# A graph layer's first stage and its mixing stage: bf16 parts made in another stage by another engine, and normalisation statistics in batches of seven tiles

### What is the reference?

```python
xn = layernorm(x)                                  # 6250 x 256
h = (xn @ W.T).reshape(n, 8, 32)
alpha = sum(h[src]*a_src) + sum(h[dst]*a_dst) + sum(relu(edge_attr @ edge_W.T + edge_b) * h[dst])
attn = softmax of leaky_relu(alpha) over the edges of one dst
gnn = segment_sum(h[src] * attn, dst) + bias
mix = expansion attention of second order (q, k, v = xn @ Wqkv.T + bqkv), projected by Wproj
x1 = x + gnn + mix
out = x1 + mixture_of_8_experts(layernorm(x1))
```

### What was edited?

1. In the first stage, the statistics are turned into deviations batch by batch: `variance(b)` and `settle(b)` for 7 tiles each. The loop over tiles starts when two batches are there, and the other 35 tiles are measured inside it, one in each turn. SP loads two batches of x, then the weights, then the rest.
2. The parts of the node tables leave the first stage, with their DMAs. In the mixing stage SP loads each tile of `src_rows` again (`load_hs`), DVE does all four steps (`parted`), and SP stores (`store_parts`).
3. The edge features' parts leave the first stage too. In the mixing stage POOL gathers them (`features`), DVE rounds and subtracts (`split`), and SP, not POOL, stores them.
4. Buffers of the mixing stage (`xr`, `rows`, `hs`, `rest`) lie in `x_all`, which is free by then.
5. In the first stage the work between the tiles comes four turns later (`relative` at turn 10 for 6, `breaks` at 18 for 14, and so on).

```diff
@@ stage_start, SP
-                for b in range(NX):
+                def load_x(b):
                     sp.dma_start(x_all[:, b * XB:(b + 1) * XB, :], ins["x"][:, b * XB:(b + 1) * XB, :]).then_inc(x_in[b], 16)
+                load_x(0)
+                load_x(1)
...
+                load_x(2)
...
+                for b in range(3, NX):
+                    load_x(b)
...
-                    if i >= LAG:
-                        d = i - LAG
-                        sp.wait_ge(part2, d + 1)
-                        for b in range(2):
-                            sp.dma_start(scr["dst_parts"][2 * d + b].rearrange("c n w -> n c w"), parts[b * WN:(b + 1) * WN, d % RP]).then_inc(d_stored[d % RP], 16)
@@ stage_start, ACT
-                act.wait_ge(var_made, 1)
-                A.activation(t1[:], var[:], ACT.Sqrt).then_inc(std_made, 1)
+                def root(b):
+                    act.wait_ge(var_made, b + 1)
+                    A.activation(t1[:, batch(b)], var[:, batch(b)], ACT.Sqrt, bias=eps[:, 0:1]).then_inc(std_made, 1)
...
-                        first_part(i)
-                    if i > 1:
-                        second_part(i - 2)
@@ stage_start, DVE
+                def variance(b):
+                    q = batch(b)
+                    dve.wait_ge(stats_made, (b + 1) * XB)
+                    V.tensor_tensor(t0[:, q], stats[:, q, 1], stats[:, q, 4], ALU.subtract)
+                    V.tensor_tensor(t2[:, q], stats[:, q, 2], stats[:, q, 5], ALU.add)
+                    link(V.tensor_tensor(total[:, q], stats[:, q, 1], stats[:, q, 4], ALU.add))
+                    link(V.scalar_tensor_tensor(out=t0[:, q], in0=t0[:, q], scalar=0.25, in1=t0[:, q], op0=ALU.mult, op1=ALU.mult))
+                    V.scalar_tensor_tensor(out=var[:, q], in0=t2[:, q], scalar=1.0 / C, in1=t0[:, q], op0=ALU.mult, op1=ALU.add).then_inc(var_made, 1)
+                def settle(b):
+                    q = batch(b)
+                    dve.wait_ge(std_made, b + 1)
+                    link(V.reciprocal(keep["rstd"][:, q], t1[:, q]))
+                    link(V.scalar_tensor_tensor(out=keep["nmr"][:, q], in0=total[:, q], scalar=-0.5, in1=keep["rstd"][:, q], op0=ALU.mult, op1=ALU.mult))
...
                 for i in range(NT + 4):
-                    if i + R - 1 < NT:
-                        normalise(i + R - 1)
-                    if 1 <= i <= NT:
-                        middle(i - 1)
-                    if i >= 4:
-                        low(i - 4)
+                    n_ = i + R - 1
+                    if n_ < NT:
+                        if n_ % XB == 0 and n_ // XB > 1:
+                            settle(n_ // XB)
+                        normalise(n_)
+                    if i + 2 * XB < NT:
+                        measure(i + 2 * XB)
+                        if i % XB == XB - 1:
+                            variance(i // XB + 2)
...
-                    for part in range(2):
-                        for b in splits(i - 1, part):
-                            remainder(b, part)
@@ stage_mix, SP
+                def load_hs(i):
+                    wait(sp, part2, i - NR + 1)
+                    sp.dma_start(hs[:, i % NR], scr["src_rows"][i]).then_inc(hs_in[i % NR], 16)
+                def store_parts(i):
+                    sp.wait_ge(part2, i + 1)
+                    for b in range(2):
+                        sp.dma_start(scr["dst_parts"][2 * i + b].rearrange("c n w -> n c w"), parts[b * WN:(b + 1) * WN, i % NR]).then_inc(d_stored[i % NR], 16)
+                for i in range(3):
+                    load_hs(i)
                 for q in range(NP - NA):
+                    for i in range(3, NT):
+                        if i - 2 + i // 16 == q:
+                            load_hs(i)
+                    for i in range(NT):
+                        if i + 3 + i // 10 == q:
+                            store_parts(i)
                     u = q % RF
                     sp.wait_ge(rows_in[u], 16 * TD * (q // RF + 1))
                     sp.dma_start(scr["pre_rows"][NA + q], rows[:, u].rearrange("p m w -> p (m w)")).then_inc(rows_kept[u], 16)
+                    if q >= 8 and q % 6 == 2 and (q - 8) // 6 < BATCHES:
+                        b = (q - 8) // 6
+                        sp.wait_ge(ef_cast, 3 * (b + 1))
+                        steps_of = scr["step_parts"].rearrange("(p u) r (q e) -> u q p r e", u=2, q=4)[b // 4, b % 4]
+                        sp.dma_start(steps_of, e_parts[0:SP, b % 2]).then_inc(ef_stored[b % 2], 16)
@@ stage_mix, DVE
+                def parted(i):
+                    u = i % NR
+                    x = rest.rearrange("p (h d) -> p h d", d=HD)
+                    dve.wait_ge(hs_in[u], 16 * (i // NR + 1))
+                    wait(dve, d_stored[u], 32 * (i // NR))
+                    V.tensor_copy(parts[:, u, 0, 0:C].rearrange("p (h d) -> p h d", d=HD), heads[:, u, :, 1:VE]).then_inc(part0, 1)
...
+                    V.tensor_tensor(x, heads[:, u, :, 1:VE], parts[:, u, 0, 0:C].rearrange("p (h d) -> p h d", d=HD), ALU.subtract).then_inc(rest1, 1)
...
+                    V.tensor_copy(parts[:, u, 1, 0:C], rest).then_inc(part1, 1)
...
+                    V.tensor_tensor(parts[:, u, :, C:HALF], rest.rearrange("p (c n) -> p c n", c=2),
+                                    parts[:, u, 1, 0:C].rearrange("p (c n) -> p c n", c=2), ALU.subtract).then_inc(part2, 1)
+                def split(b, part):
...
+                    V.tensor_copy(y, x).then_inc(ef_cast, 1)
+                    if part < 2:
+                        dve.wait_ge(ef_cast, 3 * b + part + 1)
+                        V.tensor_tensor(x, x, y, ALU.subtract).then_inc(ef_left, 1)
...
+                    if u < U:
+                        for i in range(NT * u // U, NT * (u + 1) // U):
+                            parted(i)
+                    if u > 1 and (u - 2) // 3 < BATCHES:
+                        split((u - 2) // 3, (u - 2) % 3)
```

More of the change, by code:

```diff
@@ L39 @@
 PRE_OF = 4
+BATCHES = 8
 NEG = -1.0e36
@@ L198, in stage_start @@
     PW = 3 * GE + 2
-    FX = EF * GE
     KS = 2 * KW
@@ L316, in stage_start, with batch @@
         hs_made = s.sem("hs_made")
-        part0 = s.sem("part0")
-        rest1 = s.sem("rest1")
-        part1 = s.sem("part1")
-        part2 = s.sem("part2")
         h_stored = s.sem2("h_stored", R)
-        d_stored = s.sem2("d_stored", RP)
-        def split_at(b):
-            return 6 + 4 * b
-        def splits(i, part):
-            return [b for b in range(SB) if split_at(b) + 3 * part == i]
+        def batch(b):
+            return slice(b * XB, (b + 1) * XB)
         with nc.Block() as block:
@@ L408, in _ @@
                 pool.dma_start(scr["turns"][:, KS:2 * KS].unsqueeze(0), jrow_i.rearrange("p (w k) -> p w k", k=KS)).then_inc(turns_out, 16)
-                for b in range(2, FR):
-                    features(b)
                 for b in range(SB):
@@ L536, in _ @@
                         wait(act, h_stored[u], 16 * (i // R))
[L537 removed]
                         A.copy(hs[:, u, :], ps_h[i % RT][:, 0:SRC_W]).then_inc(hs_made, 1)
[L539 to L546 removed]
+                    if 14 <= i < 14 + 2 * SB and i % 2 == 0:
+                        b = (i - 14) // 2
                         act.wait_ge(turned_, b + 1)
@@ L580, in _ @@
                     V.tensor_scalar(less[:, b, :], thr[:], last_f[:, b:b + 1], None, ALU.is_gt).then_inc(less_made, 1)
-                measure(0)
+                for i in range(XB):
+                    measure(i)
                 dve.wait_ge(e_done, 1)
@@ L1208, in released, with features @@
                         pool.wait_ge(feat_made, 2 * (g + 1))
+                def features(b):
+                    wait(pool, ef_cast, 3 * (b - 1))
+                    pool.indirect_dma_start(out=ef[0:SP, b % 2, :], out_offset=None, in_=ins["edge_f"],
+                                            in_offset=bass.IndirectOffsetOnAxis(ap=keep["tcol_i"][0:SP, b:b + 1], axis=0)).then_inc(ef_in[b % 2], 16)
                 pool.wait_ge(idx_in, 16)
                 for q in range(NP - NA):
+                    if q % 6 == 0 and q // 6 < BATCHES:
+                        features(q // 6)
                     u = q % RF
```

208 lines of the change are left out of this document (85 added, 123 removed).

### What did one profiled run look like?

The page is one execution under the profiler, slowest core; times in us unless marked ns, Lnnn a source line. Parts: engine busy times, 40 slices in busy tenths (PEclk is TensorE's granted clock), DMA queues, the critical chain, the costliest instruction groups (busy, mean ns, idle before and its releaser), DMA issues. The chain is left out here.

```text
span 3873.0 us, 73592 instructions
## 1 busy us (share of the span) xinstructions
PE 3352.3 (87%) x21975; PEld 1733.6 (45%) x21975; DVE 2699.8 (70%) x5251; ACT 2220.6 (57%) x6012; POOL 1774.6 (46%) x1859
## 2 busy tenths in 40 slices
PE   5499989977888888888888888887799999999999
PEld 4344423323333333333333333333466666666665
DVE  8399933339999999999999999999623333333333
ACT  4466555646777777777777777777333333333332
POOL 4177756647777777777777777774000000000000
PEclk8699999989999999999999999999679999999999
DMA  7667666667777777777777777775220000000000
GB/s 219 175 195 217 213 201 221 219 195 229 231 231 231 231 231 231 231 231 230 231 231 231 231 231 231 231 230 157 68 76 1 9 10 5 5 9 9 0 9 9
DMA packets 374964, 617.40 MB, mean 159 GB/s; under 512 B 83560, under 2 KB 244711, under 8 KB 374368
## 3 DMA queue, kind: packets, MB, share of 16 engines
q1 hardware_dynamic: 274098, 344.90, 28.7%
q0 software_dynamic: 93408, 257.23, 23.6%
q10 hardware_dynamic: 7104, 11.01, 0.8%
HBM read 514.64 MB, written 98.17 MB: 158 GB/s over the span
## 5 line engine op out<-in xcount | busy, mean ns | idle before, releaser
L1683 POOL DMA_INDIRECT s_rows<-scratch_src_rows,s_idx_w x1356 | 1293.2, 954 | 559.4 <-issue 273.7
L1741 PE MATMUL s_ps_a<-s_rows,s_hot_e 128*64 128x264 f32 x3616 | 508.1, 400 | 175.5 <-DVE ke_sums L1986 143.1
L2357 DVE SCALAR_TENSOR_TENSOR kx_y_all<-e_ps_o,kx_gate,kx_y_all 128x256 f32 (+1 forms) x392 | 173.6, 480 | 684.7 <-PE e_ps_o L2412 684.7
L1911 DVE SCALAR_TENSOR_TENSOR s_enc<-s_enc,s_a_dst,s_ps_d 128x512 f32<-128x512 f32 x904 | 631.2, 740 | 3.8 <-PE s_ps_d L1710 3.6
L1785 ACT ACTIVATE s_enc<-s_ps_f 128x1024 f32<-128x1024 f32 x452 | 460.5, 1019 | 256.5 <-PE s_ps_s L1723 214.8
L1993 DVE TENSOR_TENSOR s_rows<-s_rows,s_ps_x 128x1024 f32<-128x1024 f32 x452 | 545.8, 1208 | 2.1 <-ACT s_a_w L1840 2.1
L1854 ACT ACTIVATE s_hot_e<-k_iota_row,s_rel_w 128x64 f32<-128x64 f32 x1808 | 480.3, 338 | 0.4 <-PE s_ps_a L1741 0.4
L2371 ACT ACTIVATE ke_sums<-e_ps,kx_b,kx_g 128x448 f32<-128x448 f32 x224 | 162.2, 724 | 513.2 <-PE e_ps L2391 513.2
L1986 DVE TENSOR_TENSOR ke_sums<-s_ps_a,ke_sums 128x264 f32 x904 | 384.8, 426 | 79.8 <-DVE ke_sums L1986 63.6
L1741 PEld LDWEIGHTS s_ps_a<-s_rows,s_hot_e 128*64 128x64 f32 x3616 | 251.7, 137 | 392.1 <-issue 280.8
L2391 PE MATMUL e_ps<-kx_xT,ke_sums 128*128 (+1 forms) x896 | 348.4, 542 | 6.2 <-PEq L179 6.2
(11 more groups left out here) (280 smaller groups left out, 4544.5 us busy)
## 6 DMA issues: line engine op xcount, KB each, us to landing
s_table<-scratch_dst_parts SPq DMA_DIRECT2D x904, 96.0 KB
s_rows<-scratch_pre_rows SPq DMA_DIRECT2D x113, 528.0 KB, 3.8
s_relb<-scratch_rel_rows SPq DMA_DIRECT2D x226, 256.0 KB
scratch_pre_rows<-m_rows SPq DMA_DIRECT2D x57, 528.0 KB
scratch_pre_rows<-n_rows SPq DMA_DIRECT2D x56, 528.0 KB
s_rows<-scratch_src_rows,s_idx_w POOLq DMA_INDIRECT x1356
s_feat<-scratch_step_parts SPq DMA_DIRECT2D x226, 54.0 KB
s_pen_w<-scratch_pen_rows SPq DMA_DIRECT2D x228, 48.1 KB
```

What stands on the lines that cost most here:

```text
L1683: pool.indirect_dma_start(out=rows[:, d % R, m, :], out_offset=None, in_=scr["src_table"], in_offset=bass.IndirectOffsetOnAxis(ap=idx_w[:, ...
L1741: last = PE.matmul(ps_a[t * WN:(t + 1) * WN, sub, 0:SRC_W], hot_e[:, d % 3, 2 * sub + t, :], rows[:, d % R, 2 * sub + t, :], start=True, s ...
L1911: V.scalar_tensor_tensor(out=enc[:, d % 3, c, :], in0=enc[:, d % 3, c, :], scalar=a_dst[:, c:c + 1], in1=ps_d[:, c, :], op0=ALU.add, op1=A ...
```

### What were the times without the change?

| what | value |
|---|---|
| time, median of 3 runs | 3879.89 us (3879.48 to 3880.74) |
| the profiled execution's own time | 3874.79 us |
| its span, first to last instruction | 3873.0 us |
| busy: PE, DVE, ACT, POOL | 87%, 70%, 57%, 46% of the span |
| instructions | 73592 |
| mean granted clock of TensorE | 0.967 |

### What was predicted before the run?

SP's queue of store issues, pushed back by large transfers, was taken to bound the first stage. First stage -83 and mixing stage +2 on 3874.8 gave 3793.8, plus 5.1 for the median: 3799 us, range 3784 to 3834.

### What happened to the run time?

New time over old: 0.9769, so faster.

The changed kernel takes 3791.79 us (median of 4 runs, 3786.05 to 3798.34) against 3879.68 us (3878.53 to 3880.74): a ratio of 0.9769, 95% interval 0.9756 to 0.9781, so 2.3% less. The forecast was 3799 us, with a range of 3784 to 3834. The profiled execution took 3791.24 us with a span of 3788.8.

The account below looks back on a forecast made before the run.

Parts of the forecast that it names:

- rival 4: First stage: DMA engines paced it, not SP's queue, so the time stays the same, 3880 us; chance 0.02.
- Head: gain 10.6 us: Before the first stage's loop: statistics leave the path, so the loop starts at 22.6 instead of 33.25 us.
- Loop: First stage's loop: DVE, with 66 us of work, bounds it until 83 to 84 us; second stage begins about 105.
- lower bound of 95 us: Earliest start of the second stage, with no stall and DVE's instructions overlapping as before.
- Tail and stall: End of first stage: PE needs 14 us for the last 11 tiles, plus 3 for a stall on the penalties' store.
- The hand-over: Between first and second stage: landing of the last store and hand-over take 3.8 us, as before.
- 5.1 us: Whole kernel: added to the profiled-execution forecast of 3793.8 because the median of the runs lies that much higher.
- Mixing stage +2: Mixing stage: added DVE work and transfers lengthen it by 2 us, from 0 to +25, at DMA share 0.90.
- The tight place: Mixing stage, once in four units: DVE's division ends at 621.8, PE wants it at 621.94; missing could cost 2 us.
- Rival 1: Mixing stage: DMA load and SP's waits delay gathered-block stores and POOL, +23 there, total 3820 us; chance 0.20.
- Rival 3: Mixing stage: POOL becomes the bound with gathers of 1.57 instead of 0.95 us, +111, total 3908; chance 0.03.
- rival 2: First stage: TensorE partly stays at half clock, stage ends about 120, gain 68 instead of 83, total 3814; chance 0.18.

Follow-up runs that it names:

- experiment 3: Changed kernel plus one 192 KB store per tile on SP's queue in the first stage: second stage starts at 112.02 us (changed kernel 99.94), total 3804.17 us.
- experiment 9: Changed kernel without batched deviations, all statistics and one square root ahead of the loop, loads in the old order: second stage at 99.21, total 3791.31 us.
- experiment 10: Changed kernel with ScalarE instead of VectorE normalising 42 of 49 tiles: second stage at 91.31, total 3788.79 us against 3791.64 beside it.
- experiment 11: Changed kernel with the mixing stage's tiles dealt so a one-tile unit falls before the late division: 3792.24 us against 3791.64.
- experiment 1: Changed kernel plus two 2 KB stores per tile on SP's queue in the first stage: second stage at 145.83, total 3838.96 us.
- experiment 4: Changed kernel with the node parts' arithmetic also done in the first stage, without storing it there: second stage at 120.78, total 3808.07 us.
- experiment 5: Changed kernel with the node parts and their stores left in the first stage, only the features' parts moved: second stage at 152.23, total 3850.07 us.
- experiment 6: Changed kernel with the features' parts and GpSimd's stores left in the first stage, only the node parts moved: second stage at 131.75, total 3825.71 us.
- experiment 7: Changed kernel with the features' gathers and arithmetic also in the first stage but not GpSimd's eight stores there: second stage at 114.90, total 3809.7 us.

### Why was the prediction right, and where not?

**The bound.** "This stretch waits for something that is not an engine's arithmetic", and SP's queue shows it: right. The added issues alone, with 0.2 MB and no arithmetic, put back 46 of the 88 us, on another queue only 15. The rival that the DMA engines paced the stage (rival 4) fails: the stage became 88 us shorter, and the same bytes in half of the issues put back 12.

**What the 88 us were.** The pieces, each added alone: issues 46, node arithmetic 21, bytes 12; nodes as a whole 52, a little more than the longest piece and far less than their sum, as they lie beside each other. The features 32, half of it their stores. Nodes and features together are 84, and the kernel before with batched deviations is 82 behind; the batches there are the last 6 of the 88. The forecast named the queue and what pushes it back (`step_parts`, rightly); it did not say how much each was. My own theory ahead of experiment 3, that the bytes of `parts` did it, was wrong.

**The step "Head: gain 10.6 us".** The first node matmul does stand at 22.39 instead of 33.25 (forecast 22.6), but that is worth nothing in the changed kernel (experiment 9). The sum moved 18.5 us of VectorE's work into a loop bounded by VectorE and counted the start apart. In the total this cancelled, since both were in the sum; the sentence on the gain was wrong. What it lacked is that without this work in it the loop would have had PE as its bound, at a pace that makes up for the later start.

**The step "Loop", DVE 66 us, end at 83 to 84.** VectorE runs out of work at 82.4, so the time was forecast well, but two errors cancel in it. The sum of its groups' times is 72 us and not 66: the 35 statistics took 0.42 us each and not 0.33, a figure from 28 in a row that overlap, and the normalisations 17.3 us and not 15 (the small instructions took 0.17 and not 0.2). Against that its instructions overlap, and it is busy 59.7 us for this 72; the forecast had this only in its lower bound of 95 us.

**PE's tail and the end.** Tail and stall, 14 + 3 us forecast, took 14.1 together (82.4 to the end of the last matmul at 96.5). Of ScalarE's stall of 4.0 us only 1.7 reached PE, since most of it fell beside work that PE still had. The hand-over took 2.7 us and not 3.8. With VectorE's end 1 us early these are the 5 us between 105 and 99.94.

**The total.** The miss of 7 us, 3791.8 against 3799, has other parts as well. The forecast added 5.1 us, by which the median of the kernel before lay above its profiled execution; here it is 0.6. Nine executions of the changed kernel spread by 12.8 us, so that term is chance. The stages behind the first were 1.7 us longer than forecast, with the same spread. Part of the good hit is luck.

**Mixing stage +2.** It is 0 within what can be told: four more profiles of it (the changed kernel again, experiments 9 to 11) have 361.4 to 361.6 us. VectorE 224 us (forecast 228), POOL 235, DMA share 0.84 (0.90). The tight place just fits, as forecast, and moving a tile out of it gives nothing (experiment 11). Rival 1's mechanism exists, nine waits of POOL on stores, but its price is covered by POOL's slack. Rival 3 did not come: a gather of this stage has a median of 0.95 us, as before. The Trainium skill's rule that VectorE in a 2-port perf mode and GpSimd exclude each other (SBUF — State Buffer, "Who interferes with whom") was worth 41 us of gathers by the forecast's estimate; their mean went from 947 to 993 ns, 10 us for 228 of them. No run shows what made them longer. The Trainium skill's rule that a transfer issued from SP runs on the largest number of engines, up to 16, that divides its outer dimensions (DMA: Bandwidth & Descriptors, "Why a DMA increments its semaphore by 16 and not by 1") is decided by no row here; the share came out below the forecast with either.

**Half clock (rival 2).** It did not come in the changed kernel: 0.98 in the loop, against 0.75. Between 60 and 80 us, where the changed kernel has PE busy 14.3 of 20 us at a clock of 1.00, experiments 1, 4 and 5 have it busy 9.3, 13.0 and 11.7 at 0.79, 0.67 and 0.76. There part of the rival's price is in what was measured; how much was not taken apart.

### What carries over to other kernels?

Count the issues on a queue before counting bytes: 163 issues of 0.64 us were two thirds of a loop in which no engine was busy more than 60% of the time, and in the full queue a store of 2 KB cost as much as one of 96 KB. Work that bounds one stage may be free in another whose engine has room, if its place in the order of that engine leaves the next hand-over on time. Before moving an engine's work for an earlier start, work out the bound of both orders: here VectorE bounded the loop with its statistics inside and PE the one without them, and both ended at 99 to 101 us.

### What did the runs show that was not expected?

- An issue on ScalarE's queue takes 0.58 to 0.67 us in most cases, and ScalarE's next instruction waits for part of it ("0.45 <-issue"). On SP a store of `hs` takes 0.32 us behind a pause and 0.59 or more right behind a store of `parts`. Two issues per tile cost 15 us over 49 tiles.
- Eight stores issued by GpSimd's queue (513 KB each, 10.4 us to landing in that run) delayed SP's stores of 132 KB: median landing 5.4 us, against 2.5 in the run without them. A store of 192 KB per tile on SP's own queue cost 12 us in 49.
- Nine executions of the changed kernel lie between 3785.55 and 3798.34 us. In the profiled ones, with the same code from the edge stage to the end, that part takes 3020.9 to 3034.2 us, and TensorE's granted clock stays at 0.50 there for 60 us or more, for part of them with PE busy without a gap. A gain of 8.6 us, plain in the profile at the stage's boundary, moved the median by 2.9.
- In the mixing stage these 513 KB stores are SP's own, and SP's next issue pays for each of them. In order of time, in the changed kernel:

```profile
502.28 0.29 SPq L1165 DMA_DIRECT2D scratch_step_parts<-m_e_parts  x1
502.62 4.68 SPq L1142 DMA_DIRECT2D kn_x_all<-scratch_src_rows  x1
...
726.02 0.29 SPq L1165 DMA_DIRECT2D scratch_step_parts<-m_e_parts  x1
726.35 6.25 SPq L1147 DMA_DIRECT2D scratch_dst_parts<-m_parts  x2
```

  The store itself is issued in 0.29 us; the load behind the first takes 4.7 us instead of 0.6, and the two stores behind the second 6.3 instead of 1.25. Here it costs nothing that shows, since SP has over 100 us of waits in this stage; in the first stage GpSimd's stores of the same size cost 17 us (experiments 6 and 7).
